# Layer 2, dynamic 3x3 filter: nine products summed in groups of 3, 2, 2, 2 instead of 2, 2, 2, 2, 1

### Which function is being tuned?

```python
wt = _conv(y, tok_w, tok_b)                      # y is 64 channels, 16x16
wt = jax.image.resize(wt, (n, 9 * 64, 128, 128), method='bilinear')
xp = jnp.pad(x, ((0, 0), (0, 0), (1, 1), (1, 1)), mode='edge')
wr = wt.reshape(n, c, 9, h, w)
out = jnp.zeros_like(x)
for dh in range(3):
    for dw in range(3):
        out = out + xp[:, :, dh:dh + h, dw:dw + w] * wr[:, :, dh * 3 + dw]
x = x + out
```

### What was edited?

The first group takes three taps, and the single one at the end goes. GpSimd makes five adds a tile where it made four, and TensorE four identity matmuls where it made five. The second add of the group of three writes the slot that the first add wrote, so GpSimd waits for its own semaphore ahead of it. LAG, the slots and the banks stay as they are.

```diff
-    GROUPS = TapGroups((2, 2, 2, 2, 1))
+    GROUPS = TapGroups((3, 2, 2, 2))
...
                 gate(pool, prod_ready, s + 1, passed)
+                if s > f + 1:
+                    gate(pool, added, n * GROUPS.adds + GROUPS.adds_to(t) - 1, passed)
                 nc.gpsimd.tensor_tensor(PROD[:, f % NS], PROD[:, f % NS], PROD[:, s % NS], ALU.add).then_inc(added, 1)
```

### What does the profiler show before the change?

The page is one execution under the profiler, slowest core; times in us unless marked ns, Lnnn a source line. Parts: engine busy times, 40 slices in busy tenths (PEclk is TensorE's granted clock), DMA queues, the critical chain, the costliest instruction groups (busy, mean ns, idle before and its releaser), DMA issues. The chain is left out here.

```text
span 940.6 us, 12622 instructions; the slowest of 8 cores (931.9 to 940.6 us)
## 1 busy us (share of the span) xinstructions
PE 787.1 (84%) x4486; PEld 625.2 (66%) x4492; DVE 637.9 (68%) x990; ACT 394.6 (42%) x609; POOL 332.2 (35%) x238
## 2 busy tenths in 40 slices
PE   0388799799987687999999965699699994999994
PEld 0376699799983576778778754588444442899971
DVE  3778738729635777889999855412499994499416
ACT  3477848537008893444222321110378110685100
POOL 0000000000000002788889837080188773572014
PEclk9989899999997798999999978789899996898988
DMA  9000000000054200000000000070521522200008
GB/s 197 2 1 1 1 1 1 1 1 1 1 116 97 69 1 0 0 1 1 1 1 1 1 1 0 1 228 1 146 73 44 129 47 78 66 1 1 1 1 179
DMA packets 26462, 35.14 MB, mean 37 GB/s; under 512 B 4929, under 2 KB 22561, under 8 KB 24770
## 3 DMA queue, kind: packets, MB, share of 16 engines
q1 hardware_dynamic: 24626, 33.87, 15.0%
q10 hardware_dynamic: 1776, 0.47, 0.3%
HBM read 25.94 MB, written 4.19 MB: 32 GB/s over the span
## 5 line engine op out<-in xcount | busy, mean ns | idle before, releaser
L1152 POOL TENSOR_TENSOR b_ACC<-b_ACC,b_PROD 128x1016 f32<-128x1016 f32 (+3 forms) x69 | 154.5, 2239 | 415.1 <-DVE b_PROD L1286 404.7
L321 ACT ACTIVATE a_D<-a_LINE,a_COORD 128x512 f32<-128x512 f32 x192 | 119.0, 708 | 48.6 <-PE a_P L389 31.6
L1120 PE MATMUL b_P<-b_G,b_W3P 128*128 128x512 f32 (+1 forms) x300 | 96.8, 405 | 13.8 <-DVE b_PROD L1286 7.9
L389 PEld LDWEIGHTS a_P<-a_D 128*128 128x128 f32 x768 | 92.3, 197 | 18.5 <-DVE a_D L545 14.8
L545 DVE TENSOR_SCALAR a_D<-a_D 128x1024 f32<-128x1024 f32 x96 | 66.0, 688 | 56.4 <-ACT a_D L321 56.4
L389 PE MATMUL a_P<-a_D 128*128 128x128 f32 x768 | 96.9, 284 | 6.5 <-DVE a_D L545 5.2
L406 PE MATMUL a_P<-lines,a_XT 128*128 128x128 f32 x768 | 90.1, 282 | 11.2 <-DVE lines L551 11.2
L406 PEld LDWEIGHTS a_P<-lines,a_XT 128*128 128x128 f32 x768 | 89.6, 198 | 12.4 <-issue 12.4
L1889 DVE TENSOR_TENSOR WP<-d_P,g_G 128x512 f32<-128x512 f32 x144 | 90.6, 682 | 3.1 <-PE d_P L1805 2.4
L1846 POOL TENSOR_TENSOR WP<-WP 128x512 f32<-128x512 f32 x64 | 80.5, 1271 | 17.9 <-DVE WP L1889 17.2
L1817 PE MATMUL d_P<-WP,ident 128*128 128x512 f32 x160 | 82.1, 597 | 0.5 <-POOL WP L1846 0.2
(11 more groups left out here) (322 smaller groups left out, 1328.0 us busy)
## 6 DMA issues: line engine op xcount, KB each, us to landing
WP<-in_w_pairs_dram SPq DMA_DIRECT2D x4, 2080.0 KB, 11.5
WP<-in_blocks_dram SPq DMA_DIRECT2D x12, 384.0 KB, 9.1
a_D<-in_x_dram SPq DMA_DIRECT2D x8, 512.0 KB, 13.1
lines<-in_x_dram SPq DMA_DIRECT2D x8, 512.0 KB, 14.9
lines<-lines SPq DMA_DIRECT2D x128, 32.0 KB, 3.5
out_dram<-lines SPq DMA_DIRECT2D x4, 1024.0 KB, 7.5
a_XT<-in_interp_dram SPq DMA_DIRECT2D x1, 768.0 KB, 7.2
b_ACC<-in_w_dram SPq DMA_DIRECT2D x1, 576.0 KB, 6.3
```

The source lines that it names most:

```text
L321: ins = nc.scalar.activation(D[:, g % UN, m].rearrange("p r w -> p (r w)"), LINE[:, m].rearrange("p r w -> p (r w)"), ACT.Abs, bias=COORD[ ...
L389: mm = nc.tensor.matmul(P[:, ROWS[g % 4], 128 * r:128 * r + 128], D[:, g % UN, 0, r, :], D[:, g % UN, 1, r, :], start=True, stop=True)
L1120: mm = nc.tensor.matmul(P[:, 2 + 2 * (s % 2) + u, 0:m * W], W3P[:, w, t, :], (G, GL)[g][:, r0 + TR * u:r0 + TR * u + m, 1:1 + W], start=i ...
L1152: nc.gpsimd.tensor_tensor(acc(p)[:, rr, cc], acc(p)[:, rr, cc], part, ALU.add).then_inc(added, 1)
```

### How fast was the old version?

| what | value |
|---|---|
| median of 3 runs | 945.04 us (943.97 to 970.51) |
| profiled execution, its own time | 942.36 us |
| span of the profiled core | 940.6 us |
| the nine-tap multiplies (L1889), first to last start | 677.8 to 779.3 us |
| a VectorE multiply (L1889), x144 | 682 ns mean |
| a GpSimd add (L1846), x64 | 1271 ns mean |
| a half of an identity matmul (L1817), x160 | 597 ns mean |

### What happened to the run time?

The edit hardly moved the run time (+0.43%).

The changed kernel is a little slower: the ratio to the kernel before is 1.0043, with a 95% interval of 1.0023 to 1.0063, which on 945 us is +4.1 us (+2.2 to +6.0). In more than half of the executions of both kernels some cores showed a lower granted clock, which lifts the medians of all 19 runs to 962.71 us before and 972.68 us after; the ratio leaves those out, and where the experiments quote a "core median" it is the median span of the cores with a mean granted clock of 0.912 or more. The executions of the changed kernel that count took 948.92 to 951.76 us, inside the stated range of 944.5 to 952.5; the median of all doesn't lie in it.

What follows compares the result with a forecast made beforehand. The prediction took VectorE to set the pace before the change and GpSimd, by a little, after it. Terms of +1.6 (tiles), +2.4 (end) and -1 (start) made +3 us, so 948.0 us, range 944.5 to 952.5.

Steps and rivals of the forecast that it cites:

- GpSimd becoming the pacemaker of the nine-tap stage: Settled tiles: five GpSimd adds take 6.3 to 6.35 us, so GpSimd sets the pace by a little; +1.6 us over sixteen tiles.
- the reading that VectorE set the pace before: Settled tiles before the change: VectorE, busy 12.88 of 13 us, fills the 6.23 us period; freed TensorE time is worth nothing.
- the gain of 1 us at the start: First 13 us of the stage: TensorE at clock 0.78 held VectorE back; one identity matmul less wins an estimated 1 us.
- the +2.4 us at the end: Last tile: its last product passes a 1.27 us GpSimd add and GpSimd's lag, less one identity matmul; +2.4 us.
- the prediction's 0.1 us a tile: Settled tiles: four adds at 1.23 us and a waiting one at 1.4 exceed the old 6.23 us by 0.1 us a tile.
- the rival: Settled tiles: the waiting add costs nothing, VectorE keeps the pace, only the start's gain is left; 943.5 us, no separate chance.

### Why was the prediction right in its direction and wrong in its steps?

**What was forecast and what came.** Forecast was +3 us, from GpSimd becoming the pacemaker of the nine-tap stage; measured were +4.1 us (ratio 1.0043, 1.0023 to 1.0063). The direction held, and so did the main mechanism. The steps that failed are the reading that VectorE set the pace before, the gain of 1 us at the start, the +2.4 us at the end, and a piece of GpSimd work that was left out. That the sum came near is luck: these errors partly cancelled.

**The main cause, shown.** GpSimd's fifth add a tile, with the wait on its own add before it, sets the period. The period, the time of one settled tile, went from 6.23 to 6.37 us, with GpSimd busy in all of it but 0.18 us. With the fifth add left out and the grouping kept, the period was 5.99 us. With the fifth add kept but made independent of the one before, on two ordinary operands, it was 6.15 us, and layer 3 began 116.3 to 116.7 us after the first multiply on the four cores that kept the full clock in the settled tiles. Before the change that took 116.4 us in the median. After it, it took 121.2 in the median, and 119.7 on the two cores where TensorE's clock was back four to five us after the first multiply and stayed, as it did on those four. So it is the chained wait, 0.22 us a tile, that carries GpSimd past the old pace, and it is worth some 3 us in all; five free adds would just fit. The rest of the way to 121.2 lies in TensorE's clock. Taking the sums one tap later left the period at 6.37 us and the ratio at 1.0044, so TensorE's order isn't the reason.

The prediction had put GpSimd's tile at 6.3 to 6.35 us, with four adds 1.23 us apart and a waiting one at an estimated 1.4. The trace has adds 1.23 to 1.24 apart and 1.44 for the waiting one. Over the eleven tiles between the fourth and the fifteenth total the loss was 1.7 us, where the prediction's 0.1 us a tile gives 1.1 (1.6 for all sixteen). Some 1.3 us of it lie in ten tiles and 0.4 in one that took 6.64 us, for a reason that stays open: right in kind, small by a third. The Trainium skill ("Perfetto Trace Analysis", GPSIMD Engine Instruction) says to time GpSimd by the distance from start to start, not by the reported length. The trace agrees: in one settled tile the lengths read 1.26 to 1.28 us, whether the adds follow each other after 1.23 us or after 1.44. The Trainium skill ("GPSIMD Engine Reference", Instruction dispatch) also says that a following GpSimd instruction isn't held back by the one before, and that only one that waits on its semaphore waits for its data to have landed; here that shows as 0.18 us of idle time at the chained add of a settled tile, and none between its other adds.

**The step that was wrong in the reading.** The prediction said that VectorE set the pace before, as it was busy 12.88 of 13 us, and that time taken from TensorE was worth nothing. Both were false. With the fifth add left out, VectorE ran a tile in 5.99 us, nine multiplies in 5.46 us instead of 5.71. TensorE had set the 6.23: it made nine filters and five sums a tile back to back, four times 1.29 us (two filters and a sum) and once 1.07 (one filter and a sum). VectorE seemed full because its multiplies last 0.68 us and start 0.60 us apart at best, so that most of a delay is hidden in the overlap. In one settled tile before the change one multiply started 0.74 us after the one before it, with 0.05 us of idle time drawn, and another 0.68 us after it, with 0.003. The freed TensorE time was thus worth 0.24 us a tile, and the fifth add took that and 0.14 more. The sum hid the error, since the old period was 6.23 us whichever engine had set it. The Trainium skill ("Perfetto Trace Analysis", Identifying the Most-Contended Engine) takes occupancy as a fair measure, for VectorE, of how close it is to its limit; here it was 99% (12.88 of 13 us) with 4% of the time still to be had (5.99 us for 6.23), and the measurement decides.

**The start, forecast as a gain of 1 us.** The prediction held that TensorE at half clock kept VectorE back in the first tiles, so that a sum less would win 1 us. No core gained more than 0.05 us. The stage writes one total a tile; up to the second of them cores 5, 6 and 7 took 19.87 us, as before (19.92), and the other five 21.40 to 21.79. On those TensorE's granted clock stayed at its lower level, 1.2 GHz, until about ten us after the first multiply, where it had come back to 2.4 GHz after four to five on the three: in the same six us, from the fourth after the first multiply, the mean granted clock was 0.52 on core 0 and 0.92 on core 5. Before the change one core of eight had it back only after seven, and lost 0.56 us. It was back within seven us on all eight cores with the fifth add left out, with the second add of the three writing its own product's slot, and also with the chain kept and the sums taken one tap later; with the chain kept and the subtraction moved to VectorE, four cores had it late again. So the chained add alone doesn't decide it, and whether the change has a part in it stays open.

**A term that was missing.** GpSimd has one more job in the stage, a subtraction of 1.27 us. The prediction put it at nothing. While GpSimd had 1.13 us to spare a tile it cost little; once GpSimd set the pace, the two tiles around it took 14.0 us for 12.4, of which 0.3 is the longer period. The tile with it took 1.2 us more than a settled one in this kernel and also with five adds that don't wait for each other, and 0.3 us more with four adds. Moving that job to VectorE didn't win it back: VectorE took 1.65 us for it there and GpSimd starved for 1.39. On one core of eight TensorE's granted clock fell to half for 3.5 us, behind a wait of 1.95 us for the adds that the subtraction had pushed back, which cost another 1.7 us.

**The end, forecast at +2.4 us.** The prediction added a whole GpSimd add and GpSimd's lag behind the last product, less one sum. The last total came only 0.5 us later after the last multiply. But already before the change the last two sums stood behind a GpSimd add: the first of them started 0.99 us after the start of the last multiply. After the change the last sum starts 2.30 us after it, 1.3 us more, and one sum fewer, some 0.85 us, stands behind it. The lag at that point was 0.3 us: the last multiply ended at 785.09 us and the last add began at 785.38.

On a core like core 0 the terms are +1.5 (start), +1.6 (the two tiles with the subtraction), +1.7 (eleven tiles) and +0.6 (end): +5.4 us; on core 5 they make +3.8. Some 0.5 us came back in the rows' move into layer 3, and the median over the cores was +4.8 us at its start. That the whole kernel lost 4.1 us is in keeping with it, but the two can't be set equal: in the profiled pair layer 3 itself took 4.6 us longer on the slowest core, at a granted clock of 0.83 for 0.90.

**A slip in the rival.** The time for the case that the waiting add costs nothing was given as 943.5 us; with only the gain of 1 us left, 945.04 less 1 is 944.0.

### What carries over to other kernels?

When two engines stand at nearly the same period, work out each one's own period from start-to-start distances in a stretch where it isn't held back; a busy share of 99% doesn't say who sets the pace. Before work is moved to an engine with idle time, count all that this engine does in the stage, the odd jobs too, and price an operation that waits on the same engine's last one apart: here 1.44 us instead of 1.23. A sum of three by a chain of adds paid that wait here, a sum of two didn't.

### What did the runs show that I had not expected?

- VectorE's multiplies from PSUM, drawn 0.68 us long, can start 0.60 us apart; one that starts 0.68 us after the one before it shows 0.003 us of idle time.
- A GpSimd add that reads the same slot twice is short: down to 1028 ns, against 1253 ns for the shortest with two slots, and the next add starts after 1.00 us instead of 1.23.
- One more chained add in a group of two, with engines far from full, cost 1.2 us a tile: the period went from 6.23 to 7.42 us, as the timeline reads by a ring of waits through GpSimd, TensorE's program order and VectorE.
- The last subtraction, on the same 32x576 data, took 1.27 us on GpSimd and 1.65 us on VectorE while GpSimd was adding; VectorE made the same subtraction on 128x576 in 0.75 us while GpSimd was idle.
